# GpSimd waits for the landing of the gather ahead at every eighth gather of layer two

**Profile.** The page is one execution under the profiler, slowest core; times in us unless marked ns, Lnnn a source line. Parts: engine busy times, 40 slices in busy tenths (PEclk is TensorE's granted clock), DMA queues, the critical chain, the costliest instruction groups (busy, mean ns, idle before and its releaser), DMA issues.

```text
span 386.2 us, 5130 instructions
## 1 busy us (share of the span) xinstructions
PE 237.0 (61%) x1238; PEld 167.0 (43%) x1238; DVE 302.3 (78%) x840; ACT 164.7 (43%) x466; POOL 215.3 (56%) x327
## 2 busy tenths in 40 slices
PE   0391463760559668975976888875060758297680
PEld 0271341450427446654654656543040536175450
DVE  1998598999999999999999688589341657579782
ACT  4330756514347256555553252540011026637645
POOL 8217756446175687682378163115777777777400
PEclk9997596597556966988897599966576687579695
DMA  7966628656296759451156015002443445545501
GB/s 287 398 166 186 227 81 322 177 216 219 78 312 216 248 184 336 156 150 60 29 148 172 16 40 157 17 21 71 111 114 106 113 111 134 160 123 136 131 10 59
DMA packets 24514, 57.91 MB, mean 150 GB/s; under 512 B 6592, under 2 KB 14912, under 8 KB 22432
## 3 DMA queue, kind: packets, MB, share of 16 engines
q0 software_dynamic: 10032, 31.77, 29.1%
q1 hardware_dynamic: 14448, 25.77, 19.0%
HBM read 53.20 MB, written 4.33 MB: 149 GB/s over the span
## 4 chain that ended last, share of the span: by engine, by line
PE 13%; POOL 13%; DVE 12%; issue 10%; ACT 4%; DMA 3%; DVEq 0%; POOLq 0%; ACTq 0%
POOL e_ring L1079 11%; PE e_po L1447 7%; DMA e_ring<-table,e_col_i 2%; PE e_pj L1470 2%; DVE e_y L1493 1%; DVE e_weighted L1726 1%; DMA e_ring<-in_kv,e_col_i 1%; DVE e_raw L1523 1%; DVE e_left L1726 1%; DVE e_run L1694 1%; DVE e_run L1692 1%; DVE e_y L1749 1%; ACT e_prod L1296 1%; POOL e_rstd L1103 1%; PE e_pq L1394 1%
## 5 line engine op out<-in xcount | busy, mean ns | idle before, releaser
L1079 POOL DMA_INDIRECT e_ring<-in_kv,e_col_i x78 | 78.8, 1011 | 69.4 <-DVE e_col_i L1625 26.1
L1079 POOL DMA_INDIRECT e_ring<-table,e_col_i x78 | 74.8, 959 | 25.1 <-issue 23.2
L1447 PE MATMUL e_po<-e_weighted,e_sel_edges 128*128 128x264 f32 x158 | 53.7, 484 | 8.6 <-DVE e_weighted L1726 8.0
L1447 PEld LDWEIGHTS e_po<-e_weighted,e_sel_edges 128*128 128x128 f32 x158 | 35.0, 237 | 19.5 <-DVE e_weighted L1726 12.5
L1523 DVE MAX8 e_raw<-e_search 128x8 bf16<-128x512 bf16 (+2 forms) x56 | 38.7, 724 | 0.8
L1172 ACT ACTIVATE e_search<-e_search 128x2048 bf16<-128x2048 int32 x16 | 30.5, 1906 | 20.3 <-DVE e_raw L1523 12.4
L1394 PE MATMUL e_pq<-e_left,e_sel_rows 128*128 128x256 bf16 x156 | 33.1, 310 | 0.0
L1428 PE MATMUL e_po<-e_mean_row,e_diagonal 128*128 128x264 f32 x64 | 23.1, 449 | 12.4 <-ACT e_diagonal L1195 6.8
L1726 DVE TENSOR_TENSOR e_weighted<-e_ring,e_pc 128x528 f32<-128x528 f32 (+1 forms) x42 | 27.3, 678 | 4.2 <-PE e_po L1447 2.4
L1447 PE MATMUL e_po<-e_left,e_search 128*128 128x264 f32 x84 | 25.8, 464 | 1.7 <-DVE e_left L1726 1.7
L1652 DVE TENSOR_TENSOR e_prod<-e_pq,e_ring 128x512 f32<-128x512 f32 (+1 forms) x40 | 25.3, 671 | 1.8 <-DMA e_ring<-in_kv,e_col_i 0.9
(11 more groups left out here) (221 smaller groups left out, 599.2 us busy)
## 6 DMA issues: line engine op xcount, KB each, us to landing
e_search<-in_adj SPq DMA_DIRECT2D x16, 1024.0 KB, 5.1
table<-e_hx SPq DMA_DIRECT2D x16, 136.0 KB, 2.1
e_ring<-in_kv SPq DMA_DIRECT2D x1, 2112.0 KB, 13.3
out<-e_prod SPq DMA_DIRECT2D x16, 128.0 KB, 2.6
e_ring<-in_kv,e_col_i POOLq DMA_INDIRECT x78, 4.0
e_ring<-table,e_col_i POOLq DMA_INDIRECT x78, 2.8
e_xres<-in_x SPq DMA_DIRECT2D x2, 512.0 KB, 5.9
e_xres<-in_x SPq DMA_DIRECT2D x3, 256.0 KB, 6.0
```

Of the source, the lines that this page charges most:

```text
L1079: nc.gpsimd.indirect_dma_start(out=rings[layer][:, q % RING[layer], :], out_offset=None, in_=kv if layer == 0 else table, in_offset=bass.I ...
L1447: last = nc.tensor.matmul(po[n % 2][:, 0:CV], selection(layer, q, 1)[:, 0, :], weighted[plan.weighed_into(b)][:, j * CV:(j + 1) * CV], sta ...
```

**Timings so far.**

| what | us |
|---|---|
| time, median of 3 runs | 387.06 |
| the profiled execution's own time | 387.88 |
| its span in the trace | 386.2 |
| DVE busy | 302.3 (78%) |
| PE busy | 237.0 (61%) |
| POOL busy | 215.3 (56%) |
| ACT busy | 164.7 (43%) |
| layer-two gathers, 78 on POOL | 74.8, 959 ns each |
| idle time of POOL just before them | 25.1, most of it "issue" |
| layer-two score adds on DVE, idle before them | 23.1, ended by the landing of gathers |

**Computes.**

```python
# layer one: 8 heads of 32, dot-product scores
scores = jnp.einsum('hnd,hmd->hnm', q, k)
scores = jnp.where(adj > 0, scores, NEG_FILL)
out = jnp.einsum('hnm,hmd->hnd', softmax(scores), vv)
# layer two: additive scores of projected features
h = (x @ W_w.T + W_b).reshape(Bn, H, D)
e = leaky_relu(s_src[:, None, :] + s_dst[None, :, :], negative_slope=0.2)
e = jnp.where(adj[:, :, None] == 0, -1000000000.0, e)
h_prime = elu(jnp.einsum('ijh,jhd->ihd', softmax(e, axis=1), h))
# around them
x = _layernorm(x + L0(x, x2, v, adj))
x = _layernorm(x + L1(x, adj, W_w, W_b, a))
```

**Modification.** Ahead of the gathers q = 8, 16, 24, 32, 40, 48, 56, 64 and 72 of layer two GpSimd waits until gather q - 1 has landed (with its pair q - 2, as they share a semaphore). The data moved and computed are the same. The scheduler's estimate for such a gather is raised from 1.25 to 2.6 us; since it orders the stages of all engines, their order may change too.

```diff
+BREAK = 8
@@ gather_stages
-            put("POOL", 1.25, 100 * layer + g, ("gather", layer, q), *after, lag=2.5)
+            put("POOL", 2.6 if layer and q % BREAK == 0 else 1.25, 100 * layer + g, ("gather", layer, q), *after, lag=2.5)
@@ GpSimd's program, at each gather
                         pool.wait_ge(s("weighted_ready"), plan.batch0[1, 0])
+                    if layer and q and q % BREAK == 0:
+                        arrived(pool, 1, q - 1)
                     if layer and plan.behind(q) > plan.behind(q - 1):
                         pool.wait_ge(s("weight_turned"), NG + plan.behind(q))
```

**After the run.** Run time went up by 4.9%.

The changed kernel takes 406.15 us (median of 9 runs, 404.56 to 407.81) against 386.94 us before (10 runs, 386.05 to 389.4): 19.2 us more, a ratio of 1.0486 with a 95% interval of 1.0454 to 1.0517. Beside the kernel before on another occasion it took 407.45 against 388.13 us (1.0482, 1.0438 to 1.0525).

A forecast was written before the change was run, and what follows sets the result against it. The prediction took GpSimd's chain of gathers to bound the kernel from 264.6 us on; 387.1 + 23.4 for the waits - 2 given back at the end made 408 us, 8 times in 10 between 401 and 413 us.

The forecast's parts named there:

- GpSimd's chain of gathers bounds the kernel from 264.6 us on: Layer two: 78 gathers start every 1.25 us, nothing else holds one back, and whatever delays them delays the end.
- A wait costs landing plus issue less one step: GpSimd's gathers: next start about 3.8 us after the one ahead instead of 1.25; 2.6 us lost each, 23 us for nine.
- The prediction's way to the other side: Gather landings shorten to 1.3 us when the queue is drained and engines' backlog hides the breaks; time stays at 386 us.
- Some is given back at the end: Last group's tail on PE and DVE: groups come further apart, the tail finds engines freer, 2 us off.
- The changed stage order can cost or give 1 or 2 us: DVE and PE: their changed order of stages can cost or give 1 or 2 us.
- the term of the waits: GpSimd's chain of gathers: nine waits at 2.6 us each, 23.4 us in the sum.

**Why the prediction was right, and where it missed.**

The kernel became slower by 19.2 us (386.94 to 406.15 us). The main cause is that GpSimd's stream of gathers sets the pace of layer two, and each of the nine waits holds it until the gather just issued has landed. The kernel issues the 78 gathers of layer two (q = 0 to 77) one after the other, one every 1.25 us, and waits ahead of q = 8, 16, 24, 32, 40, 48, 56, 64 and 72. In the changed kernel the nine steps over a wait take 32.5 us instead of 11.3, and the last gather starts 20.7 us later, counted from the first. With the waits alone, and every engine's stage order left as it was, the kernel took 409.7 us in one comparison (387.6 us before) and 407.9 us in another (388.1 us before).

- *GpSimd's chain of gathers bounds the kernel from 264.6 us on, so that what delays it delays the end.* Right for the nine waits. With only the waits at q = 8, 16, 24 and 32, the gathers ended 8.5 us later and the kernel took 8.0 us more (395.6 against 387.6 us). The chain of waits of the kernel before ran over PE, DVE and ACT between 313 and 353 us, but that was no slack in which an early delay could vanish. The gathers aren't the only bound close by: with the new stage order and no waits the time grew by 4.0 us while the gathers took only 0.8 us more. The Trainium skill, page Perfetto Trace Analysis, section DMA Instruction — SWDGE (GPSIMD), says that a GpSimd DMA's bar ends when its descriptors have been written and not when the data are there. The trace agrees: bars of 0.95 us, landings 2.7 to 4.0 us after their start.
- *A wait costs landing plus issue less one step: 3.5 + 0.3 - 1.25 = 2.6 us, nine times, 23 us.* The mechanism is right, and the term is 10% too large: 21.3 us, or 2.4 us each. Two misses in it cancel in part. The landing of 3.5 us was read from two rows of the chain that ended last, which picks out slow landings; the median over the gathers of layer two is 2.8 us, and the nine landings waited for took 2.7 to 3.8 us, 3.1 us in the mean. The 0.3 us from the landing to the next gather were 0.2 to 0.3 us at the first five waits and 0.7 to 0.8 us at the last four, 0.5 us in the mean. That the term came within 10% is partly luck. The prediction's way to the other side, landings that shorten to about 1.3 us when the queue is drained, didn't come: the median stayed at 2.8 us. That the landing costs, and not the wait, was shown by nine waits at the same places for a gather issued five steps earlier: the gathers took 97.4 us, as before (97.3 us). The Trainium skill, DMA: Bandwidth & Descriptors, section Anatomy of one DMA — SWDGE (gpsimd) path, fits a DMA of this path by 2.0 us plus the bytes at 436 GB/s, most of the constant being the receipt of the write; by it, these gathers of 128 x 272 floats (139 KB) would be an estimated 2.3 us. The trace has 2.7 us at the least, and the trace decides.
- *Some is given back at the end, 2 us.* Right in size: after the last score add the kernel ran another 18.4 us, before it was 20.1 us, so 1.7 us. The reason given, groups further apart, is only part of it: with the waits and the old order the tail was 19.6 us, so that 0.5 us go with the distance and 1.2 us with the new order, as far as two profiled executions of either and one of the kernel before can tell.
- *The changed stage order can cost or give 1 or 2 us.* In the changed kernel nothing contradicts it: beside each other, the new and the old order with the same nine waits took 407.5 and 407.9 us. But no reason was given for the size, and it holds only together with the waits. The order alone, without waits, took 391.6 us against 387.6: 4.0 us, twice the most that was allowed. DVE adds the scores of the last two groups only after divisions that wait for PE and after nearly all of the weighing of the group ahead, so that these adds no longer follow the landings; the last one came 105.9 us after the first gather instead of 101.5. It was luck that this didn't show in the sum: the waits hide it, as with gathers 20 us later the adds wait for landings again (3.88 us of idleness before the last). The two parts of the change don't add up: 4.0 us for the order alone and 20 to 22 us for the waits alone make 19 us together.

The terms add up to 387.1 + 23.4 - 2 = 408.5 us, given as 408 us, against 406.15 us measured. Nearly all of the difference is from the term of the waits (23.4 us forecast, 21.3 us measured).

**What to carry to other kernels.**

Where one engine issues transfers in an even stream and its consumers wait for landings, as in this kernel's layer two, the stream's step is the pace. A wait for the transfer just issued cost here its landing and the restart less one step (2.4 us), and the early waits counted in full; a wait for one issued five steps earlier was free. For the price of a wait take the landings of the transfers in question, or their median, and not those that stand in the chain that ended last, since that chain picks out the slow ones (here 3.3 and 3.5 us against a median of 2.8 us). An estimate in a static scheduler is a change of its own: run it without the work that it describes, since its cost can be hidden in the combination.

**What the runs showed of the hardware.**

The landing time of a gather varied with its place in the program and hardly from run to run. The gather ahead of q = 16 landed 2.7 to 2.8 us after its start in the five profiled executions (of three kernels) that waited for it, and the one ahead of q = 48 after 3.6 us in the four (of two kernels) that waited for it. What makes some places slow wasn't tried.

The restart after a wait varied too: the next gather started 0.2 to 0.3 us after the landing at q = 8 to 40 and 0.7 to 0.8 us after it at q = 48 to 72, in every execution with these waits. So the longest step, 4.33 to 4.36 us at q = 48, is a landing of 3.6 us and a restart of 0.7 us. Why the later restarts are slower wasn't tried.

Draining the stream every eighth gather didn't change the rate at which the following ones were issued (1.25 us) nor the median landing (2.8 us).
